# Batch norm totals taken in raw units before the last round, with a reordered head and small coefficients on another engine

## The edit

The totals of earlier rounds are converted to the raw units of PSUM (bn_to_raw) before the last statistics come in, so the last groups are no longer converted; the constants for it are made once in each pass (raw_constants), and the gain, the variance floor and the mean's sign and bias take the conversion up in bn_coefficients. The statistics of round (15, 2) of the first pass are read from PSUM. Four small coefficients of the last pass move from VectorE to ScalarE (last_coefficients), which also does one more part of pair 0 before its seeds. At the head there are 9 keep-busy matmuls for 5, ScalarE does piece 3 of pair 0 ahead of the first evacuations, and two pieces of group statistics of pair 2 go behind the low part of pair 1. Before the first boundary's combination there are 11 keep-busy matmuls for 14.

```diff
@@ -567,7 +570,7 @@
             pool.wait_ge(bn_sums[1], len(BN_GROUPS[1]))
             nc.gpsimd.memset(bn_flat, 0.0).then_inc(diag_clear, 1)
             pool.wait_ge(diag_clear, 2)
-            pool.wait_ge(skip_coef, 3)
+            pool.wait_ge(bn_coef_ready[1], 1)
             for h in range(2):
                 half = slice(C * h, C * h + C)
                 nc.gpsimd.tensor_scalar(scale_diag[half, half], bn_avg[half, half], A2[half], 2.0 * NP * NQ, ALU.mult,
@@ -686,10 +689,10 @@
             nc.scalar.copy(par[:, :], params_ps).then_inc(params_ready, 1)
             hi_and_act(0, 1)
             hi_and_act(0, 2)
+            hi_and_act(0, 3)
             sc.wait_ge(params_ready, 1)
             sc.wait_ge(evac_scale_ready, 1)
             evacuate(0, 0, 0)
-            hi_and_act(0, 3)
             evacuate(0, 0, 1)
             gn_sqrt(1)
             evacuate(0, 0, 2)
@@ -822,13 +825,26 @@
                 nc.scalar.activation(sums_in(q), sums_in(q), ACT.Identity, bias=again_w[:, 2:3],
                                      scale=bn_w[:, 1, 10:11]).then_inc(seeded, 1)
 
+            def last_coefficients():
+                sc.wait_ge(bn_coef_ready[1], 1)
+                i = PAIR3[IN_PSUM]
+                w = lambda c: bn_w[:, 1, c:c + 1]
+                nc.scalar.activation(skip_b[:, :], gn_b_all[:, :], ACT.Identity, bias=B2).then_inc(skip_coef, 1)
+                nc.scalar.activation(w(10), A2, ACT.Identity, scale=evac_scale[:, 1:2])
+                nc.scalar.activation(again_w[:, 2:3], A2, ACT.Identity, bias=B2, scale=par[:, 3:4]).then_inc(again_coef, 1)
+                sc.wait_ge(skip_coef, 3)
+                nc.scalar.activation(w(11), A2, ACT.Identity, bias=skip_b[:, i:i + 1], scale=par[:, 3:4]).then_inc(last_affine, 1)
+
             sc.wait_ge(first_shift, 2)
             first_affine(1)
-            sc.wait_ge(skip_coef, 3)
+            first_affine(2)
+            last_coefficients()
             sc.wait_ge(last_affine, 1)
-            for k in range(3):
-                seed_last(k)
-                first_affine(k + 2)
+            seed_last(0)
+            first_affine(3)
+            seed_last(1)
+            first_affine(4)
+            seed_last(2)
             sc.wait_ge(kept_warm, 1)
             seed_last(3)
             for u in (2, 3):
@@ -906,6 +922,23 @@
                 setup_step(nc.vector.tensor_scalar(bn_affine[:, 1, 0:1], par[:, 4:5], 0.5, None, ALU.mult))
                 setup_step(nc.vector.tensor_copy(bn_affine[:, 1, 1:2], par[:, 5:6]))
 
+            def raw_constants(ph, rounds):
+
+                scale, bias = evac_scale[:, ph:ph + 1], par[:, 3 * ph:3 * ph + 1]
+                c = lambda n: raw_part(ph, n)
+                dve.wait_ge(params_ready, 1)
+                dve.wait_ge(evac_scale_ready, ph + 1)
+                nc.vector.tensor_scalar(c(0), bias, -1.0, None, ALU.mult)
+                nc.vector.tensor_scalar(c(7), scale, -1.0, None, ALU.mult)
+                nc.vector.tensor_scalar(c(2), bias, -2.0, None, ALU.mult)
+                setup_step(nc.vector.tensor_scalar(c(6), scale, SCALE_FLOOR, None, ALU.max))
+                nc.vector.tensor_scalar(c(3), c(0), float(rounds), None, ALU.mult)
+                nc.vector.tensor_scalar(c(4), c(0), c(0), float(rounds), ALU.mult, ALU.mult)
+                setup_step(nc.vector.reciprocal(c(1), c(6)))
+                nc.vector.tensor_tensor(bn_affine[:, ph, 0:1], bn_affine[:, ph, 0:1], c(1), ALU.mult)
+                setup_step(nc.vector.tensor_tensor(c(5), c(1), c(1), ALU.mult))
+                setup_step(nc.vector.tensor_scalar(c(6), c(5), BN_EPS, None, ALU.mult))
+
             def conv2_matrix():
                 dve.wait_ge(transposed, 2)
                 nc.vector.tensor_scalar(wmat[1][:, :, :].rearrange("p t o -> p (t o)"), wt_ps[:, 0:NT], pow2[:, 0:1], None,
@@ -1021,9 +1054,11 @@
                         dve.wait_ge(bn_sums[ph], g)
                     last = (ph, t, q) == (0, NP - 1, NQ - 1)
                     raw = last or (ph, t) == (1, NP - 1)
-                    if raw:
+                    if (ph, t, q) == (0, NP - 1, NQ - 2):
+                        dve.wait_ge(evacuated[ph], NQ * t + q + 1)
+                        rows = [bank_of(ph, t, BUF[q], s)[:, 0:CH] for s in range(2)]
+                    elif raw:
                         dve.wait_ge(round_done[ph], NQ * t + q + 1)
-                        dve.wait_ge(evac_scale_ready, ph + 1)
                         rows = [bank_of(ph, t, q, s)[:, 0:CH] for s in range(2)]
                     else:
                         dve.wait_ge(evacuated[ph], NQ * t + q + 1)
@@ -1036,17 +1071,13 @@
                     ins.then_inc(bn_seen[ph], 1)
                     taken[ph] += 1
                     if n + 1 == BN_GROUPS[ph][g]:
-                        bn_accumulate(ph, first, n + 1, raw)
-
-            def bn_accumulate(ph, first, stop, raw):
+                        bn_accumulate(ph, first, n + 1)
+
+            def bn_accumulate(ph, first, stop):
                 step = bn_steps[ph]
                 mean, second = bn_mv[:, 0:1], bn_mv[:, 1:2]
                 dve.wait_ge(bn_seen[ph], stop)
                 step(nc.vector.bn_aggr(bn_mv[:, :], bn_tup[:, 0:2 * (stop - first), :].rearrange("p a b -> p (a b)")))
-                if raw:
-                    scale = evac_scale[:, ph:ph + 1]
-                    nc.vector.tensor_scalar(mean, mean, scale, par[:, 3 * ph:3 * ph + 1], ALU.mult, ALU.add)
-                    step(nc.vector.tensor_scalar(second, second, scale, scale, ALU.mult, ALU.mult))
                 ins = nc.vector.scalar_tensor_tensor(out=second, in0=mean, scalar=mean, in1=second, op0=ALU.mult, op1=ALU.add)
                 if stop == BN_GROUPS[ph][-1]:
                     ins.then_inc(bn_sums[ph], 1)
@@ -1065,6 +1096,16 @@
                 step(nc.vector.scalar_tensor_tensor(out=bn_acc[0][:, :], in0=ytotal, scalar=0.5 / CH, in1=bn_acc[0][:, :],
                                                     op0=ALU.mult, op1=ALU.add))
 
+            def bn_to_raw(ph):
+
+                step = bn_steps[ph]
+                total, squares_total = bn_acc[ph][:, 0:1], bn_acc[ph][:, 1:2]
+                c = lambda n: raw_part(ph, n)
+                step(nc.vector.scalar_tensor_tensor(out=squares_total, in0=total, scalar=c(2), in1=squares_total, op0=ALU.mult,
+                                                    op1=ALU.add))
+                nc.vector.tensor_scalar(total, total, c(3), c(1), ALU.add, ALU.mult)
+                step(nc.vector.tensor_scalar(squares_total, squares_total, c(4), c(5), ALU.add, ALU.mult))
+
             def bn_coefficients(ph):
                 step = chain(bn_chain[ph])
                 v = lambda c: bn_w[:, ph, c:c + 1]
@@ -1073,8 +1114,8 @@
                 half_gamma, beta = bn_affine[:, ph, 0:1], bn_affine[:, ph, 1:2]
                 dve.wait_ge(bn_combined[ph], 1)
                 step(nc.vector.tensor_scalar(v(2), mean, mean, second, ALU.mult, ALU.subtract))
-                nc.vector.tensor_scalar(neg_var, v(2), 0.0, BN_EPS, ALU.min, ALU.subtract).then_inc(bn_var_ready[ph], 1)
-                step(nc.vector.tensor_scalar(neg_mean, mean, -1.0, None, ALU.mult))
+                nc.vector.tensor_scalar(neg_var, v(2), 0.0, raw_part(ph, 6), ALU.min, ALU.subtract).then_inc(bn_var_ready[ph], 1)
+                step(nc.vector.tensor_scalar(neg_mean, mean, raw_part(ph, 7), raw_part(ph, 0), ALU.mult, ALU.add))
                 dve.wait_ge(bn_sd_ready[ph], 1)
                 nc.vector.tensor_tensor(v(7), root, half_gamma, ALU.mult)
                 step(nc.vector.scalar_tensor_tensor(out=v(6), in0=root, scalar=root, in1=neg_var, op0=ALU.mult, op1=ALU.mult))
@@ -1082,20 +1123,12 @@
                 if ph == 1:
                     nc.vector.scalar_tensor_tensor(out=first_b, in0=v(8), scalar=neg_mean, in1=first_beta, op0=ALU.mult,
                                                    op1=ALU.add).then_inc(first_shift, 1)
-                shift = nc.vector.scalar_tensor_tensor(out=v(9), in0=v(8), scalar=neg_mean, in1=beta, op0=ALU.mult, op1=ALU.add)
-                if ph == 0:
-                    shift.then_inc(bn_coef_ready[0], 1)
-                else:
+                nc.vector.scalar_tensor_tensor(out=v(9), in0=v(8), scalar=neg_mean, in1=beta, op0=ALU.mult,
+                                               op1=ALU.add).then_inc(bn_coef_ready[ph], 1)
+                if ph == 1:
                     dve.wait_ge(first_shift, 2)
                     y = out_of(0)[:, 0:CUTS0[1]]
                     nc.vector.tensor_scalar(y, y, A2, first_b, ALU.mult, ALU.add).then_inc(first_moved, 1)
-                    nc.vector.tensor_scalar(v(10), v(8), evac_scale[:, 1:2], None, ALU.mult)
-                    step(shift)
-                    nc.vector.tensor_scalar(skip_b[:, :], gn_b_all[:, :], v(9), None, ALU.add).then_inc(skip_coef, 1)
-                    dve.wait_ge(skip_coef, 3)
```

(19 more changed lines are left out.)

## The program it belongs to

```python
def _gn(v, G=32, eps=1e-05):       # two channels to a group, each image
    m, s = mean and var over the group
    return (g - m) / jnp.sqrt(s + eps)

def _L0_conv_ref(x, w1, b1, gamma1, beta1, w2, b2, gamma2, beta2):
    identity = x
    out = conv3x3(x, quantize_weight(w1, 8), b1)       # 64 -> 64 channels, padding 1
    out = jax.nn.relu(batchnorm(out, gamma1, beta1))   # mean, var over all images and pixels
    out = conv3x3(out, quantize_weight(w2, 8), b2)
    out = batchnorm(out, gamma2, beta2)
    return jax.nn.relu(out + identity)

x = x + _L0_conv_ref(_gn(x), ...)
```

## Baseline

| | us |
|---|---|
| median of 3 runs | 529.47 |
| lowest, highest | 527.82, 530.9 |
| profiled execution, its own time | 527.85 |
| its span | 526.0 |
| PE busy | 486.3 (92%) |
| DVE busy | 432.5 (82%) |
| ACT busy | 355.1 (68%) |

### Its profile

One profiled execution on the slowest core, in us unless ns is written; L12 is line 12 of the kernel. 1 busy time (PEld: TensorE's weight loads), 2 busy tenths in 40 slices (PEclk: granted clock), 3 DMA queues, 4 the chain that ended last, 5 costly groups with the idle time before them and its releaser, 6 DMA issues.

```text
span 526.0 us, 22457 instructions
## 1 busy us (share of the span) xinstructions
PE 486.3 (92%) x10390; PEld 411.8 (78%) x10390; DVE 432.5 (82%) x624; ACT 355.1 (68%) x398; POOL 93.0 (18%) x155
## 2 busy tenths in 40 slices
PE   4999999999999999999999999999997898995880
PEld 2899999999999787899888888988886467553440
DVE  8999989999999856997988898787886989974550
ACT  4898899999899955766555555666522799474450
POOL 2026366666551500010000000000001000000000
PEclk9999999999999999999999999999998999998996
DMA  8934775433333000014343300000066999999997
GB/s 284 351 132 135 266 278 173 173 129 133 131 135 131 10 7 7 2 50 170 134 155 131 126 4 2 4 3 4 4 212 228 346 383 414 424 425 422 425 429 336
DMA packets 23093, 96.12 MB, mean 183 GB/s; under 512 B 8152, under 2 KB 9560, under 8 KB 18264
## 3 DMA queue, kind: packets, MB, share of 16 engines
q1 hardware_dynamic: 22816, 94.40, 47.0%
q10 hardware_dynamic: 184, 0.30, 0.2%
HBM read 59.88 MB, written 33.89 MB: 178 GB/s over the span
## 4 chain that ended last, share of the span: by engine, by line
PE 81%; DMA 8%; DVE 6%; issue 1%; ACT 1%; SPq 0%; DVEq 0%; ACTq 0%
PE conv_ps L1342 72%; PE conv_ps L1464 4%; DMA xa<-in_x_dram 4%; DMA out_dram<-xa 3%; PE conv_ps L1487 2%; PE conv_ps L1510 2%; DVE slots L1229 1%; DVE slots L1223 1%; DMA slots<-in_x_dram 1%; DVE xa L1245 1%; DVE small L924 1%; DVE slots L1245 0%; PE conv_ps L1305 0%; DVE split L1252 0%; ACT split L615 0%
## 5 line engine op out<-in xcount | busy, mean ns | idle before, releaser
L1342 PE MATMUL conv_ps<-split,wmat 64*64 64x385 f16 (+3 forms) x9216 | 380.6, 324 | 2.0 <-ACT split L615 1.7
L1342 PEld LDWEIGHTS conv_ps<-split,wmat 64*64 64x64 bf16 x9216 | 341.6, 107 | 37.1 <-issue 3.4
L649 ACT ACTIVATE slots<-conv_ps,par,evac_scale 128x784 f32<-128x784 f32 x124 | 123.8, 998 | 95.6 <-PE conv_ps L1342 94.0
L1035 DVE BATCH_NORM_STATS2 bn_tup<-slots 128x6 f32<-128x392 f32 x166 | 81.9, 556 | 14.6 <-ACT slots L649 14.6
L1464 PE MATMUL conv_ps<-slots,bn_tup 128*128 128x392 f32 x160 | 55.3, 506 | 10.4 <-ACT conv_ps L784 10.3
L924 DVE BATCH_NORM_STATS2 small<-slots 128x6 f32<-128x448 f32 x112 | 61.7, 615 | 0.5 <-DMA slots<-in_x_dram 0.5
L1002 DVE TENSOR_TENSOR split<-slots,split 128x3136 f16<-128x3136 f32 (+4 forms) x36 | 57.2, 1608 | 3.9 <-ACT slots L629 0.9
L1464 PEld LDWEIGHTS conv_ps<-slots,bn_tup 128*128 128x128 f32 x160 | 30.9, 195 | 34.6 <-issue 13.8
L1004 DVE SCALAR_TENSOR_TENSOR split<-slots,split 128x3248 f16<-128x3248 f32 (+3 forms) x18 | 53.6, 2979 | 2.3
L980 DVE TENSOR_SCALAR slots<-slots,bn_w 128x3248 f32<-128x3248 f32 (+3 forms) x18 | 30.4, 1689 | 20.9 <-ACT split L605 20.4
L605 ACT ACTIVATE split<-slots,bn_w 128x3248 f16<-128x3248 f32 x14 | 43.2, 3083 | 0.0
(11 more groups left out here) (146 smaller groups left out, 361.9 us busy)
## 6 DMA issues: line engine op xcount, KB each, us to landing
slots<-in_x_dram SPq DMA_DIRECT2D x51, 392.0 KB, 5.4
slots<-in_x_dram SPq DMA_DIRECT2D x11, 1568.0 KB, 10.2
out_dram<-slots SPq DMA_DIRECT2D x9, 1568.0 KB, 21.1
split<-in_x_dram SPq DMA_DIRECT2D x4, 1568.0 KB, 16.3
y_spill<-slots SPq DMA_DIRECT2D x3, 1624.0 KB, 6.5
slots<-y_spill SPq DMA_DIRECT2D x3, 1624.0 KB, 7.0
out_dram<-slots SPq DMA_DIRECT2D x6, 784.0 KB, 7.5
y_spill<-slots SPq DMA_DIRECT2D x2, 1568.0 KB, 5.6
```

The source lines that it names most:

```text
L649: nc.scalar.activation(dst, src, ACT.Identity, bias=bias, scale=scale, accum_out=total).then_inc(evacuated[ph], 1)
L1035: ins = nc.vector.bn_stats(bn_tup[:, 2 * (n - first) + s, :], rows[s])
L1342: return nc.tensor.matmul(bank[:, r0:r1, w0:w1], lhs, rows[:, top + r0:top + r1, w0 + kx - 1:w1 + kx - 1], start=n == 0 and part is hi_all ...
```

## Measured

Change in run time: -0.41%.

| | before | after |
|---|---|---|
| median | 529.38 us (527.5 to 534.41, 20 runs) | 527.85 us (526.23 to 529.3, 20 runs) |
| profiled execution, its own time | 527.85 us | 528.3 us |
| its span | 526.0 us | 526.5 us |

The ratio of after to before is 0.9959, 95% interval 0.9944 to 0.9974: a small gain, 1.53 us by the two medians and 2.2 us (1.4 to 3.0) by the ratio. The two profiled executions stand the other way round, by 0.5 us, so the end of one profile can't answer the question here. What it can answer is how long each stretch took up to the last pass.

A forecast was written before the change was run, and what follows sets the result against it. TensorE was taken to bound the two convolution passes, transfers the last pass, with serial batch norm chains between. Gains of 1.1 + 0.5 + 0.3 less 0.1 made 1.8 us: 527.5 us predicted, likely 525.6 to 529.4.

The forecast's parts named there:

- The last boundary: Batch norm chain before the last pass: two conversion instructions go (0.49 us), small coefficients move to ScalarE; 1.1 us gained.
- The small coefficients: After the first part's affine at the last boundary: moving them from VectorE to ScalarE gains about 0.7 us.
- the gain passes to the end: Last pass: transfers are saturated from the first store on, so starting 1.1 us earlier ends the kernel 1.1 us earlier.
- The first boundary: Batch norm chain between the convolution passes: the same two instructions go, 0.46 to 0.49 us, all on the path.
- The late seeds: ScalarE, last pass: seeds start about 1 us later, but VectorE needs them some 7 us on, so no cost.
- The constants: Head: some ten small VectorE instructions, about 1.6 us, ahead of a low part with similar slack; 0 to 0.2 us lost.
- The head: Start of the kernel: TensorE's 0.28 us wait for the second pair's low part goes, as two statistics pieces move behind it.
- The sum: Whole kernel: 1.1 + 0.5 + 0.3 - 0.1 = 1.8 us gained.
- the slow case: Constants stall both convolution passes and later seeds hold up first finishes, 1.5 us each beyond the gain: about 530.8 us.

## Review

### Why the prediction was right, and where one step was wrong

The main cause of the gain is that the two serial chains of small instructions at the batch norm boundaries got shorter, by 0.44 us at the first and 1.07 us at the last, and that the passes behind them, as far as the runs show, took up none of it. Those two make 1.51 us; the medians say 1.53 us (529.38 to 527.85 us). The ratio's 2.2 us (1.4 to 3.0) leaves open whether there is more; no trace shows a place for it. The forecast was 1.8 us, to 527.5 us.

- **The last boundary, forecast 1.1 us: right in mechanism and in size, 1.07 us, though made up a little differently.** From the last statistics to the first sum of pair 0 the distance fell from 5.26 to 4.26 us. With the totals in raw units alone, which takes two conversions out of the chain, it was 4.82 us; with the four small coefficients moved to ScalarE alone it was 4.69 us. So the parts are 0.44 and 0.57 us and add up to 1.00 us. The small coefficients had been put at 0.7 us. The other 0.07 us stood in no term of the forecast: with the conversions VectorE also lost a semaphore wait ahead of the last statistics, which now start 0.48 us after the start of the last convolution matmuls, where it was 0.55 us. Nearly all of these instructions handle one number to a partition and still take 0.15 to 0.29 us each, and 0.19 us from start to start in a dependent chain (3.73 us for 20). The Trainium skill, page "VectorE: DVE Perf Modes", section on the TRN2 errata, says that instructions that read SBUF pay a fixed extra cost each, not one in proportion to their size; the trace agrees so far that even one number takes 0.15 us or more.
- **That the gain passes to the end: right in effect, shown more firmly at the last boundary for a delay than for a gain.** With 20 small instructions added at the last boundary, the first store was issued 3.77 us later after the last statistics, and the kernel took 533.22 us instead of 529.25 us, 3.97 us more (3.5 us by the ratio, 2.3 to 4.8). Behind the first boundary the second convolution pass takes 189.78 us from its first to its last matmuls before and after, so its 0.44 us pass on whole. The forecast had transfers saturated from the first store to the end; in the profile before the share of the DMA engines is 0.86 between 408 and 412 us, and only from 412 us on are they busy all the time (share 1.01, 416 GB/s between 412 and 520 us). The delay passed on all the same.
- **The first boundary, forecast 0.5 us: right, 0.44 us.** Two instructions worth 0.49 us went. The variance's floor is now read from a tile, not given as a constant, and its instruction takes 0.21 us instead of 0.15 us: that gave back 0.06 us. The same holds at the last boundary. With the totals in raw units alone the first boundary took 3.91 us, as in the whole change. The new conversion of the totals takes 0.74 us, more than the gap of 0.62 us that it was put into, but this cost nothing: VectorE had 0.23 us to spare ahead of the last round's statistics, and their aggregation starts 1.32 us after the start of ScalarE's move out of PSUM in both kernels.
- **The late seeds: right that they cost nothing.** ScalarE's first seed for pair 1, the pair that waits in PSUM, starts 0.70 us later (406.05 for 405.35 us), but VectorE takes pair 1 up at the same distance from the first sum as before (8.15 us in both).
- **The constants, forecast 0 to 0.2 us lost: nothing to be seen.** They take 1.20 us on VectorE in the first pass and put the low part of pair 14 back by as much, and TensorE runs through: the 568 matmuls between the two groups of weight transposes took 23.76 us, and 23.77 us before. The second pass kept its 189.78 us.
- **The head, forecast 0.3 us gained: wrong.** The step that failed was that TensorE's gap of 0.28 us near 26 us was a wait for the second pair's low part. The profile calls the gap "issue", which means no wait that it shows, and the low part's end near 26.3 us was a coincidence. After the change the low part is ready at about 25.8 us and the gap still ends at 26.30 us. The head's edits alone gave 529.58 us against 529.25 us (ratio 0.9994 to 1.0027). Twelve more matmuls ahead of the first convolution, taking about the same time together, made the gap begin 12.66 us after the first convolution matmul instead of 13.17 us, and last 0.79 us, with its end still at 26.30 us. The gap is tied to a place in TensorE's instructions, behind 349 matmuls in all, and the four keep-busy matmuls more of the change move that place by four matmuls (13.01 us in both kernels that have nine).
- **The sum came out 0.3 us above the traces, and the head's term alone is 0.3 us.** The other errors nearly cancel: 0.06 and 0.03 us too much at the two boundaries, and 0.1 us of loss for the constants that no trace shows. Two figures don't follow from the forecast's own terms: 529.47 - 1.8 is 527.67 us, not 527.5, and the slow case with 3 us lost on top of that is 530.7 us, not 530.8. Neither decides anything in a range of 525.6 to 529.4 us.

What the gap waits for is not shown by an experiment, but the traces point at the instructions themselves. The Trainium skill, page "Runtime: NRT & Kernel Launch", section on instruction fetch mechanics, says that an engine's instructions stream in by DMA in blocks of 256 and that crossing a block is mostly hidden. The trace agrees on the blocks: the queue that the page of the profile before names "q8 instruction" moved 81 packets, 1.33 MB, while TensorE ran 10390 matmuls and as many weight loads, about 257 to a packet, an estimate from these counts. The gaps are the part that isn't hidden. In all seven kernels one packet starts between 23.7 and 24.0 us, lands 1.0 to 1.1 us later, and the gap ends 1.3 to 1.6 us after that (before: landed at 25.02 us, end at 26.34 us). Where a second gap stands at 37 us, with the head alone and with the raw totals alone, the packet ahead of it started at 35.6 us; in the five others it started between 33.6 and 34.1 us and there is no gap. So a late packet fits every gap, and the packet at 24 us was late and not slow. Why it starts then is open. That the loads of x, which keep the DMA engines full until about 24 us (share 1.05 between 20 and 24 us, 0.21 between 24 and 28 us, in the profile before), hold the block up was not tried, and at 35.6 us the same cause isn't shown.

### What to carry to other kernels

In a chain of instructions on one number to a partition, count instructions, not work: each cost 0.15 to 0.3 us here, so move what can be done on the earlier totals ahead of the last result, and hand what the next instruction doesn't need to another engine. It pays to the full only where the stretch behind has no slack, and one kernel with a few microseconds of delay put in at that point shows this far more plainly than the gain itself does: here 3.8 us put in cost 4.0 us by the medians. Where single executions differ by more than the gain, compare the distance between two events of each boundary, which repeated within 0.03 us here, and not the ends. Where the profile names a gap "issue", don't credit it to the operand that happens to be ready then: see first whether it moves with the number of instructions ahead of it.

### What the runs showed of the hardware that was not expected

- TensorE's gap in the head begins 13.17 us after the first convolution matmul with 5 keep-busy matmuls ahead, 13.01 us with 9, 12.66 us with 17, and ends at 26.3 to 26.4 us in all of them: matmuls of no use ahead of such a place make the gap longer and don't move its end.
- Gaps of the same kind come in some executions and not in others: 0.66 and 0.72 us at 37 us with the head alone and with the raw totals alone, 0.14 us at 73 us after the change, 0.25 us at 63 us with the instructions added, 0.17 us at 131 us with the 17 short matmuls, none of these before. Each of them, and each gap at 26 us, ends 1.2 to 1.6 us after a 16 KB packet of the instruction queue q8 has landed.
- A semaphore wait whose event is long past seems to cost time where an engine is waited for: in both kernels with one such wait less ahead of the last statistics they started 0.07 us sooner, 0.48 for 0.55 us after the start of the last matmuls. No run took out the wait alone.
- With all DMA engines busy, the rate differs from one execution to the next: between 412 and 520 us 416 GB/s before, 415 after, 407 with the head alone. The spread of the tail, 2.9 us, is larger than the whole effect of the change.
